# Attention over a graph: the seven loads of x are issued one after each of the first seven rounds of steps

**Profile.** How to read it: one execution, slowest core, us unless ns; L and a number is a source line. 1 busy time by engine, 2 the same in 40 slices (tenths; PEclk the granted TensorE clock), 3 DMA queues, 4 the chain that set the end, 5 groups by cost and what they waited for, 6 DMA issues and landing times. The chain is left out here.

```text
span 5860.3 us, 100372 instructions
## 1 busy us (share of the span) xinstructions
PE 4100.5 (70%) x20273; PEld 3347.6 (57%) x20274; DVE 3854.7 (66%) x12148; ACT 2005.0 (34%) x5887; POOL 3575.3 (61%) x3478
## 2 busy tenths in 40 slices
PE   0114665888788788887868777787777777754776
PEld 0112224766666666666756666666666666643665
DVE  8995455767767676766446666666666666645666
ACT  2110001424333333334534444444444444423221
POOL 0214776777777776762007777777777777745444
PEclk9555557989899998989876677777777777756888
DMA  2103555656666665653136666666666666681000
GB/s 73 47 19 103 158 158 162 193 162 193 181 180 185 179 191 170 195 158 98 41 101 156 156 158 157 157 156 156 157 156 157 156 158 157 157 93 50 13 13 19
DMA packets 547573, 780.43 MB, mean 133 GB/s; under 512 B 198308, under 2 KB 414731, under 8 KB 547143
## 3 DMA queue, kind: packets, MB, share of 16 engines
q0 software_dynamic: 184064, 544.81, 34.6%
q1 hardware_dynamic: 363204, 232.08, 16.0%
HBM read 731.35 MB, written 38.76 MB: 131 GB/s over the span
## 5 line engine op out<-in xcount | busy, mean ns | idle before, releaser
L2002 POOL DMA_INDIRECT att_gathered<-rows_dram,att_cols x1664 | 1635.7, 983 | 583.2 <-issue 405.3
L1010 POOL DMA_INDIRECT near_rows<-xn_dram,first_nodes x1620 | 1588.6, 981 | 619.7 <-issue 383.3
L2111 PE MATMUL att_sums_ps<-att_gathered,att_is_dst 128*128 128x260 f32 x3328 | 1324.7, 538 | 333.2 <-ACT att_gathered L2083 311.2
L2111 PEld LDWEIGHTS att_sums_ps<-att_gathered,att_is_dst 128*128 128x128 f32 x3328 | 787.7, 261 | 471.6 <-DVE att_is_dst L2030 322.6
L2083 ACT ACTIVATE att_gathered<-att_gathered 128x64 f32<-128x64 f32 x3328 | 872.1, 332 | 0.0
L2100 PEld LDWEIGHTS att_node_ps<-keep_node,att_to_edge 128*128 128x128 f32 x3328 | 675.0, 254 | 339.9 <-issue 249.0
L1072 DVE TENSOR_TENSOR first_acc<-mix_near_ps,first_acc 128x256 f32 x1320 | 556.8, 422 | 387.3 <-PE mix_near_ps L1026 169.4
L1026 PE MATMUL mix_near_ps<-near_rows,near_is_src 128*128 128x256 bf16 x3960 | 594.7, 291 | 187.5 <-DVE first_acc L1072 186.0
L2100 PE MATMUL att_node_ps<-keep_node,att_to_edge 128*128 x3328 | 557.0, 277 | 214.4 <-DVE att_to_edge L2026 214.4
L2076 ACT ACTIVATE att_gathered<-att_scores 128x8 f32<-128x8 f32 x832 | 173.5, 209 | 1251.3 <-DVE att_scores L2047 1245.9
L1579 ACT ACTIVATE mix_hidden<-mix_wide,w_bn 128x448 f32<-128x448 f32 x448 | 324.2, 724 | 731.1 <-PE mix_wide L1422 711.7
(11 more groups left out here) (323 smaller groups left out, 7180.1 us busy)
## 6 DMA issues: line engine op xcount, KB each, us to landing
att_rows<-dst_list SPq DMA_DIRECT2D x832, 128.0 KB
mix_weights<-in_L_ffn_W SPq DMA_DIRECT2D x112, 256.0 KB
att_gathered<-rows_dram,att_cols POOLq DMA_INDIRECT x1664, 3.1
near_rows<-xn_dram,first_nodes POOLq DMA_INDIRECT x1620
mix_weights<-in_L_ffn_Wo SPq DMA_DIRECT2D x56, 256.0 KB
att_cols<-pair_list SPq DMA_DIRECT2D x832, 2.0 KB
xn_dram<-prep_parts SPq DMA_DIRECT2D x7, 1344.0 KB
rows_dram<-mix_rows SPq DMA_DIRECT2D x49, 132.0 KB
```

Of the source, the lines that this page charges most:

```text
L1010: pool.indirect_dma_start(out=near.rows[:, t % RING, :], out_offset=None, in_=keep.xn_dram[:, :], in_offset=bass.IndirectOffsetOnAxis(ap=k ...
L2002: pool.indirect_dma_start(out=gathered[:, u, g, :], out_offset=None, in_=keep.rows_dram[:, :], in_offset=bass.IndirectOffsetOnAxis(ap=cols ...
L2111: last = pe.matmul(sums_ps[u % TILES][:, 0:ROW], is_dst[:, u % MASKS, g, :], gathered[:, u % ASLOTS, g, 0:ROW], start=(g == 0), stop=(g == ...
```

**Old kernel.**

| | us |
|---|---|
| median of 3 runs | 5861.9 |
| lowest and highest of them | 5843.04, 5869.48 |
| the profiled execution's own time | 5862.14 |
| its span in the profile | 5860.3 |
| GpSimd busy with the gathers of `attend` (L2002) | 1635.7 in 1664 instructions |
| GpSimd idle just before them | 583.2 |
| TensorE busy with the sums of `attend` (L2111) | 1324.7 in 3328 matmuls |

**Reference program.**

```python
def _L1_gnn_ref(features, src, dst, W_fc, W_al, W_ar, W_res):
    ft = einsum('nd,hdo->hno', features, W_fc)
    a1 = einsum('hno,hoa->hna', ft, W_al); a2 = einsum('hno,hoa->hna', ft, W_ar)
    def head(ft_h, a1_h, a2_h, Wr_h):
        z = leaky_relu(a1_h[dst, 0] + a2_h[src, 0], 0.01)
        e = _segment_softmax(z, dst, N)[:, None]
        return relu(segment_sum(e * ft_h[src], dst, num_segments=N) + features @ Wr_h)
    ...
x = x + _L0_gnn_ref(_layernorm(x), src, dst, ...)
x = x + _L0_ffn_ref(_layernorm(x)[None], ...)[0]
x = x + _L1_gnn_ref(_layernorm(x), src, dst, ...)
x = x + _L1_ffn_ref(_layernorm(x)[None], ...)[0]
```

**Modification.** The seven loads of `x` no longer stand ahead of the wait for the table and of the loop over the rounds. The first seven rounds are written out, outside the loop, and after the loads of each of them SyncE issues one load of `x`. The loop takes the other 45 rounds. The number and the size of all transfers are the same.

```diff
                 regs = registers(sp, "att_first", ASLOTS)
-                for n in range(NSB):
-                    sp.dma_start(keep.x[:, n * SB:(n + 1) * SB, :],
-                                 keep.x_dram[n * TOK:(n + 1) * TOK, :].rearrange("(b p) d -> p b d", p=P)).then_inc(x_in, 16)
                 sp.wait_ge(tables_in, 32)
-                with sp.Fori(0, AROUNDS) as i:
+
+                def take_steps(i):
                     firsts = step_values(sp, regs, step_edge, i, E)
                     for u, first in enumerate(firsts):
...
                         sp.dma_start(rows[:, u % MASKS, :], keep.dst_list[bass.ds(first, STEP)].partition_broadcast(P)
                                      ).then_inc(rows_in[u % MASKS], 16)
+                for n in range(NSB):
+                    take_steps(n)
+                    sp.dma_start(keep.x[:, n * SB:(n + 1) * SB, :],
+                                 keep.x_dram[n * TOK:(n + 1) * TOK, :].rearrange("(b p) d -> p b d", p=P)).then_inc(x_in, 16)
+                with sp.Fori(NSB, AROUNDS) as i:
+                    take_steps(i)
                 sp.wait_ge(x_in, 16 * NSB)
```

**Estimate beforehand.** The prediction took attention to be bound by GpSimd's gathers; 5861.9 us less 12 us for the earlier first gather, with nothing or a microsecond lost to x loads, gave 5850 us, range 5834 to 5868.

**Effect.** Change in run time: -0.23%.

| | us |
|---|---|
| before, median of 12 runs | 5861.23 (5843.04 to 5877.82) |
| after, median of 12 runs | 5847.68 (5841.95 to 5862.74) |
| ratio, with its 95% interval | 0.9977 (0.9966 to 0.9987) |
| after, the profiled execution: own time, span | 5847.68, 5845.9 |

The change makes the kernel 13.5 us faster, a quarter of a per cent. The interval leaves no room for "no difference", but it lies within half a per cent.

A forecast was written before the change was run, and what follows sets the result against it.

The forecast's parts named there:

- the 12 taken: Start of attention: gain of 12 us taken from a first gather some 13.5 us earlier, as part may be lost.
- GpSimd sets the pace, so an earlier first gather is an earlier end: Attention stage: GpSimd issues a gather each 1.286 us, so the stage ends a fixed number of gathers after the first.
- When the first gather starts: Start of attention: first cols issued near 3045.9, first gather near 3048.5 instead of 3062.14, some 13.5 us earlier.
- about 2.1 us: SyncE at the start of attention: time from its last x issue (3052.37) to the first cols issue before.
- The estimated 2 to 3 us for landing: Start of attention: time for the first cols to land after the change, finding an empty queue.
- Behind the data, or behind the issue: Before: SyncE spends 12.48 us issuing seven x loads; cols land behind their data, first gather 7.7 us after cols issue.
- What the memset takes away: Start of attention: VectorE's memset until 3054.44 delays the first terms, which release the ninth step's loads; part may be lost.
- The gathers lose nothing or a microsecond: Seven x loads in the midst of the gathers: expected cost in all, nothing or a microsecond.
- 80 GB/s were free: DMA engines amid the gathers, 66% busy at 157 GB/s: about 80 GB/s free, 0.92 MB absorbed in some 11 us.
- the lead of a step's `cols` over its gathers: Ninth step: cols issued at 3067.37, gathers at 3082.7, a lead of 15 us, more than one x load takes.
- The other side: Seven rounds: x loads hold back cols and rows, GpSimd idles 6 us each, 5892 us; slower by over 0.5% had 0.06.

**Why the prediction was right, and which of its terms were off.**

**The cause.** The main cause of the 13.5 us is that the first loads of the attention's steps no longer stand behind 6.4 MB of `x` in SyncE's queue, so that GpSimd, which sets the pace of the stage, starts its 1664 gathers earlier: 6.42 us behind the first table load instead of 22.88. The prediction named this chain and summed it to 12 us; 5861.2 us became 5847.7 where 5850 was forecast. That the total came so near is in part luck: the shift of the first gather was 4.5 us larger than the 12 taken, and some 3 us were lost later where the sum had none. With the rounds written out but `x` still first the kernel took 5861.07 us, no different from before, and its first gather came 22.99 us behind the table load, so nothing else in the edit is seen to contribute.

**GpSimd sets the pace, so an earlier first gather is an earlier end.** Right. The 42 rounds behind the disturbed ones took 1731.4 us against 1730.8, and the last two with the stage's end 142.4 against 141.4; most of the shift, 13.35 of 16.46 us, was carried through to the end.

**When the first gather starts.** The mechanism was right and the size too small. The prediction took 13.5 us of shift, of which it dared 12, and it was 16.46. It put the first `cols` issue at 3045.9, and it came at 3043.70, in a stage that had begun 0.8 us later. The step that failed is the moment of that issue: "about 2.1 us", the gap between the last `x` issue and the first `cols` issue before, set behind the moment at which VectorE began its memset. That moment isn't when the tables land: SyncE issued `cols` 1 us before VectorE's memset began (3044.67), and so 3 us earlier, against the stage's start, than the prediction had it. How the 3 us divide between tables that landed earlier and a gap shorter than 2.1 us the traces don't show. The estimated 2 to 3 us for landing was right (3043.70 to 3046.50, 2.8 us).

**Behind the data, or behind the issue.** The prediction named both, the 12.48 us that SyncE spent on seven issues and the data ahead of `cols`. A lone `x` load is issued in 0.43 to 0.53 us; seven in a row took 12.48 us, and 18.60 us in the midst of gathers. In the kernel before, the first three of the seven took 0.6 us or less each and the other four 2.55 to 2.85, about the 2.6 us that the data of one takes at 348 GB/s. So the two look like one thing, an issue that waits for room behind earlier data; what SyncE waited for there no trace shows. With `x` issued at the same time by ScalarE on its own queue, the DMA engines were just as full (333 to 338 GB/s), but the first gather started 11.8 us behind the table load instead of 22.9, and the kernel took 5851.93 us. Two thirds of the shift, 11.05 us, are thus the place in the queue, 9.6 of them because SyncE was not held and issued `cols` that much earlier; one third, 5.41 us, is put down to the contention for the engines. The Trainium skill says in DMA: Bandwidth & Descriptors, section "Queues, rings and completion order", that each DMA engine consumes a queue's descriptors in ring order and goes round between the queues that have work; by that rule a small load is held by what is ahead in its own queue and only shares with the other, and these two traces agree.

**What the memset takes away.** VectorE clears its accumulator for 10.7 us at the start of the stage, and the loads of the ninth step wait for VectorE's first terms. The prediction feared that part of the gain would be lost, as these come only behind the memset. They did come late: the ninth step's `cols` were issued at 3059.90, 16.2 us behind the first. Nothing was lost by it, for their gathers were due only 7.2 us later.

**What seven x loads in the midst cost.** "The gathers lose nothing or a microsecond" became 1.5 us in the first eight rounds, little more than executions differ by there. Two terms that led there were mis-sized. The prediction held that 80 GB/s were free and a load would need some 11 us, from 66% busy at 157 GB/s. When the first load of `x` passed, the engines moved 333 to 349 GB/s, not the 238 that this division gives. In the 6 us from 3078 to 3084 they moved 1.88 MB, 0.94 MB more than at 157 GB/s, so by that estimate the load was through in about 6 us. A busy share measured on gathers of rows of 1056 bytes says little of what the same engines do with a large plain load. The second term is the lead of a step's `cols` over its gathers, from the issue of the one to the start of the other, which the prediction took as 15 us from the first round. In an undisturbed later round of the changed kernel it was 12.1 to 13.6 us for the ninth step and only 10.0 to 10.9 for the seventh; behind an `x` load it was 9.0 to 12.1 and 7.0 to 9.6. Both errors together still left GpSimd supplied.

**The other side.** As the strongest way to a slower kernel, the prediction named `x` loads that hold back the small loads until GpSimd idles for 6 us in each of seven rounds, 5892 us. That did not come: none of its waits in these rounds is longer than 0.31 us. The mechanism is real, though. With all seven loads issued in one piece after the first round, GpSimd stood idle for 14.6 us and the kernel took 5860.44 us, as slow as before; issued in pairs after each of the first four rounds they cost no more than one by one that could be seen (5847.16 us).

**What to carry to other kernels.**

In a queue, the small load that starts a stage's pace-setting engine goes first, and bulk that is needed only at the stage's end goes behind it, in pieces that fit into the lead of the loads it delays. Judge the piece by the shortest such lead: here it was 10 us in an undisturbed round, 0.9 and 1.8 MB at once left 7 us or more of it, and 6.4 MB left none. If the order within one queue can't be changed, try another queue for the bulk: here that made the kernel 9 to 11 us faster, by the ratio or by the medians, and the order 13.5 us, and the 95% intervals of the two ratios overlap.

**What the runs showed of the hardware.**

- An issue on SyncE's queue can block: a load of 896 rows of 1 KB took 0.43 us to issue alone, 1.04 us for two, and 12.48 us for seven, of which the fourth to the seventh took 2.55 to 2.85 us each, near the 2.6 us that the data of one takes at 348 GB/s.
- With two hardware queues and the engines full, a 2 KB load and the start of the gather behind it took 6.3 us from the issue; 2.8 us with the engines nearly idle, and 7.7 us behind what was left of 6.4 MB in its own queue.
- In the last two rounds of the stage GpSimd waits up to 9 us at once in the kernel before and up to 12 us in the others, for `cols` or for the sums; for `cols` alone 45.6 us in all in the kernel before. The DMA engines are full there at half the rate: from 5000 to 5100 us, still in the regular rounds, they are 63% busy at 156 GB/s, and from 5150 to 5200 us 101% busy at 83 GB/s, as the two lines of the kernel before show (from, to, length, busy us of PE, PEld, DVE, ACT and POOL, granted clock, DMA share, GB/s). Why the same kind of transfers fills them there was not tried, and it is larger than all that this change moved.

```profile
5000.00:5100.00 100.00, 79.31 (x311) 66.58 (x309) 65.59 (x276) 45.21 (x195) 76.12 (x78) 0.68 0.63 156
5150.00:5200.00 50.00, 31.07 (x94) 25.56 (x92) 18.70 (x77) 12.80 (x55) 22.48 (x25) 0.50 1.01 83
```
